# Expert outputs summed in a chain, the beginning of an image in another order, and the scan's state summed by TensorE

## What was changed

In the scan, VectorE no longer adds the decayed state and the new part. TensorE leaves the accumulation of the new part open, waits for GpSimd's decayed state, adds it with an identity matmul into the same PSUM region, and ScalarE copies the sum to the state. At the beginning of an image, the first two units' projections and convolutions are placed ahead of and between the tiles of step sizes, the softplus of the second half is cut in two, and the running sums are split two cuts at a time. Among the experts, ScalarE copies the tile's gates and makes the first expert's product; VectorE adds the other seven in a chain of scalar-tensor-tensor operations; GpSimd no longer sums halves. GpSimd's addition of the next image's position no longer waits for the weighing.

```diff
 # TensorE, the scan
                         for half in range(2):
-                            ins = mm(px[half * DS:(half + 1) * DS, XS:XS + P], btok[j][:],
-                                     xd[j][:, 1, half * P:(half + 1) * P], start=True, stop=True, skip_group_check=True)
-                        ins.then_inc(state_mm, 1)
+                            mm(px[half * DS:(half + 1) * DS, XS:XS + P], btok[j][:],
+                               xd[j][:, 1, half * P:(half + 1) * P], start=True, stop=False, skip_group_check=True)
+                        pe.wait_ge(hd_ready, HEAD + m + 1)
+                        mm(px[:, XS:XS + P], ident[:], hd[j], start=False, stop=True, skip_group_check=True).then_inc(state_mm, 1)
 # ScalarE, the scan: keep_state(i, 0, m) after the gate's tanh, keep_state(i, 1, m + 1) after the next decay_exp
+                def keep_state(i, j, m):
+                    act.wait_ge(state_mm, HEAD + m + 1)
+                    af(state[i][:, 1 - j, :], px[:, XS:XS + P], ACT.Copy).then_inc(state_ready, 1)
 # VectorE, the scan
-                    def update_state(i, j, m):
-                        dve.wait_ge(state_mm, HEAD + m + 1)
-                        dve.wait_ge(hd_ready, HEAD + m + 1)
-                        v.tensor_tensor(state[i][:, 1 - j, :], hd[j], px[:, XS:XS + P], ALU.add).then_inc(state_ready, 1)
...
 # VectorE, the beginning: these lines now stand behind the convolutions of units 0 and 1
-                for half in range(2):
-                    step_bias(half, b)
-                softplus(0, b)
-                softplus(1, b)
-                for half in range(2):
-                    scale_factors(half, b)
-                    for cut in (2 * half, 2 * half + 1):
-                        split_sums(cut, b)
+                step_bias(0, b)
+                softplus(0, b, 0, len(LOG1P))
+                step_bias(1, b)
+                softplus(1, b, 0, len(LOG1P) // 2)
+                scale_factors(0, b)
+                split_sums((0, 1), b)
+                softplus(1, b, len(LOG1P) // 2, len(LOG1P))
+                scale_factors(1, b)
+                split_sums((2, 3), b)
...
 # ScalarE, the beginning: the parts of two cuts, and one copy of 96 rows for two of 32
+                for cut in cuts:
+                    act.wait_ge(cum_mm, b * CUTS + cut + 1)
+                    af(cum[0:96, cut * CT:(cut + 1) * CT], (pyy, pd)[cut % 2][0:96, :], ACT.Copy).then_inc(cum_high, 1)
+                for cut in cuts:
+                    act.wait_ge(cum_rest, b * CUTS + cut + 1)
+                    af(cum[0:96, cut * CT:(cut + 1) * CT], cr[cut % 2], ACT.Copy).then_inc(cum_mid, 1)
+                for cut in cuts:
+                    act.wait_ge(cum_low, b * CUTS + cut + 1)
+                    af(cum[64:96, cut * CT:(cut + 1) * CT], cr[cut % 2][64:96, :], ACT.Copy).then_inc(cum_ready, 1)
...
 # VectorE, the experts
-                def weigh(h, e, s):
...
-                    v.tensor_tensor(mix[h][:], (px, pd)[h][:].rearrange("c (e n) -> c e n", e=NE),
-                                    gate.unsqueeze(2).broadcast_to([P, NE, P]), ALU.mult).then_inc(weighed, 1)
-                def quarter(h, e):
...
+                def weigh(h, e):
+                    dve.wait_ge(first_ready, e + 1)
+                    for r in range(1, NE):
+                        if r > 1:
+                            dve.wait_ge(chain_step, e * (NE - 2) + r - 1)
+                        ins = v.scalar_tensor_tensor(expert_sum[h], (px, pd)[h][:, r * P:(r + 1) * P], gate_row[h][:, r:r + 1],
+                                                     expert_sum[h], ALU.mult, ALU.add)
+                        ins.then_inc(chain_step if r < NE - 1 else weighed, 1)
 # ScalarE, the experts; the order is weigh_first(h, e - 2), copy_tile(h, e) for each tile e
+                def copy_tile(h, e, s):
+                    act.wait_ge(expert_mm, HEAD + e - 1)
...
+                    af(xst[h], brf[1][:, cols], ACT.Copy).then_inc(xst_ready, 1)
+                    act.wait_ge(weighed, HEAD + e - 1)
...
+                    af(gate_row[h], gate, ACT.Copy).then_inc(row_copied, 1)
+                def weigh_first(h, e):
+                    act.wait_ge(expert_mm, HEAD + e + 1)
+                    act.wait_ge(comb_mm, HEAD + e - 1)
+                    act.wait_ge(row_copied, e + 1)
+                    af(expert_sum[h], (px, pd)[h][:, 0:P], ACT.Copy, scale=gate_row[h][:, 0:1]).then_inc(first_ready, 1)
```

More of the change, by code:

```diff
@@ L144, in hybrid_kernel @@
         cum = sb("cum", [P, L + UT], BF16)
+        lower = sb("lower", [P, 1])
         sums = sb("sums", [P, 8])
@@ L172, in hybrid_kernel @@
                .rearrange("c (s e) -> c s e", e=NE) for i in range(4)]
-        half_sum = [y4[i][:].rearrange("c j (e n) -> c (j e) n", n=P) for i in range(2)]
-        quarter_sum = [y.rearrange("c (e n) -> c e n", n=P) for y in (inside[:, 0, :], inside[:, 1, :])]
+        expert_sum = [y4[i][:, 0, 0:P] for i in range(2)]
+        gate_row = [y4[i][:, 1, 0:NE] for i in range(2)]
         C = slice(DS, P)
@@ L227, in hybrid_kernel @@
             ("power_copied", "powers_in", "factors_ready", "split_step", "factors_split", "branch_normed"))
-        factors_mm, quarter_step = sem("factors_mm"), sem("quarter_step")
+        factors_mm, chain_step, row_copied = sem("factors_mm"), sem("chain_step"), sem("row_copied")
         proj_in, experts_in = sem("proj_in"), sem("experts_in")
@@ L234, in hybrid_kernel @@
         skip_made = sem("skip_made")
+        past_cleared, lower_set = sem("past_cleared"), sem("lower_set")
         sums_dve, sums_step = sem("sums_dve"), sem("sums_step")
@@ L246, in hybrid_kernel @@
             ("proj_copied", "squares_ready", "rstd_ready", "k_ready", "q_ready", "xst_ready"))
-        ln_ready, half_ready, quarter_ready, x_copied, x_tap0, bc_tap0 = (sem(n) for n in
-            ("ln_ready", "half_ready", "quarter_ready", "x_copied", "x_tap0", "bc_tap0"))
+        ln_ready, first_ready, x_copied, x_tap0, bc_tap0 = (sem(n) for n in
+            ("ln_ready", "first_ready", "x_copied", "x_tap0", "bc_tap0"))
         dtx_ready, lna_ready, cum_ready, acc_ready, xbc_ready, mix_ready = (sem(n) for n in
@@ L384, in _ @@
         def _(pool):
-            head_start(pool, (staged, hd_ready, half_ready))
+            head_start(pool, (staged, hd_ready))
             pool.memset(ones[:], 1.0)
@@ L463, in _ @@
                 with pool.Fori(0, L // (2 * P)) as s2:
-                    e = pool.snap(b * (L // P) + s2 * 2)
                     rows = bass.ds(s2 * ROWS, ROWS)
@@ L470, in _ @@
                             pool.wait_ge(local_mm, (b + 1) * LOCAL_PE)
+                            pool.wait_ge(xp_ready, (b + 1) * SLABS + s2)
                         else:
                             pool.wait_ge(row_added, b * SLABS + s2 + 2)
-                        pool.wait_ge(weighed, HEAD + e + h + 1)
-                        pool.wait_ge(quarter_ready, HEAD + e + h - 1)
-                        pool.tensor_tensor(half_sum[h], mix[h][:, 0:4, :], mix[h][:, 4:8, :], ALU.add).then_inc(half_ready, 1)
+                        pool.tensor_tensor(sv[:], epsy[:], epsy[:], ALU.mult).then_inc(image_begun, 1)
                         if h == 0:
@@ L495, in project_steps @@
                 for i in range(NBR):
-                    weights, out = w_in[:, i, 616:648], px[i * 32:(i + 1) * 32, (t % 2) * TT:(t % 2 + 1) * TT]
+                    weights, out = w_in[:, i, 616:648], pyy[i * 32:(i + 1) * 32, (t % 2) * TT:(t % 2 + 1) * TT]
                     rows = slice(t * TROW, (t + 1) * TROW)
@@ L544, in _ @@
                 pe.wait_ge(out_ready, HEAD + b * (L // P))
+                pe.wait_ge(staged, HEAD + (b * (NG + 1) + 1) * NBR)
+                project_x(0, 0, (0, 1), x_mm)
+                project_x(0, 0, (2,), bc_mm)
                 for t in range(NT):
@@ L551, in _ @@
                         turn_steps(t - 1)
+                    if t == 1:
+                        pe.wait_ge(x_copied, HEAD + b * (CONVS + 1) + 1)
+                        project_x(1, 0, (0, 1), x_mm)
+                        pe.wait_ge(bc_copied, HEAD + b * CONVS + 1)
+                        project_x(1, 0, (2,), bc_mm)
                 pe.wait_ge(steps_copied, (b + 1) * NT)
                 turn_steps(NT - 1)
-                pe.wait_ge(staged, HEAD + (b * (NG + 1) + 1) * NBR)
-                project_x(0, 0, (0, 1), x_mm)
-                project_x(0, 0, (2,), bc_mm)
                 for half in range(2):
@@ L609, in _ @@
                 spread_decays(0, 0)
[L610 to L613, removed]
                 turn_and_pair(0, 0, b * SILUS, b * AHEAD, b * (NG * NBR))
@@ L835, in combine @@
                 def combine(h, e, s):
-                    pe.wait_ge(quarter_ready, HEAD + e + 1)
+                    pe.wait_ge(weighed, HEAD + e + 1)
                     pe.wait_ge(out_ready, HEAD + e - 1)
@@ L842, in combine @@
```

(133 more changed lines are left out.)

## The program it belongs to

```python
def _mamba(u, Wi, cw, Alog, dtb, Dp, nw, Wo):          # for each of 4 scan orders
    zxbcdt = u @ Wi
    z, xBC, dt = zxbcdt[..., :DIN], zxbcdt[..., DIN:DIN + CONVCH], zxbcdt[..., DIN + CONVCH:]
    xBC = silu(conv1d_depthwise(xBC, cw))               # 4 taps along the scan
    dt = softplus(dt + dtb)
    dA = exp(dt * -exp(Alog))
    def step(h, inp):                                   # h: 8 heads x 32 x 64
        h = dA_t * h + (dt_t * x_t) * B_t
        y = einsum('bhdn,bn->bhd', h, C_t)
    ...
# experts, for every token
expert_out = einsum('bnd,edc->bnec', x, expert_w) + expert_b      # 8 experts, 128 x 128
out = sum over the two chosen experts of gate * expert_out
```

## Baseline

| | us |
|---|---|
| median of 3 runs | 9296.41 (9294.48 to 9303.95) |
| the profiled execution, its own time | 9306.26 |
| span of the profiled execution | 9304.4 |
| VectorE (DVE) busy in the span | 8049.0 (87%) |
| TensorE (PE) busy, matmuls | 7641.9 (82%) |
| ScalarE (ACT) busy | 5104.6 (55%) |
| GpSimd (POOL) busy | 1489.2 (16%) |

### Profiler output for the unedited kernel

The page is one execution under the profiler, slowest core; times in us unless marked ns, Lnnn a source line. Parts: engine busy times, 40 slices in busy tenths (PEclk is TensorE's granted clock), DMA queues, the critical chain, the costliest instruction groups (busy, mean ns, idle before and its releaser), DMA issues.

```text
span 9304.4 us, 203706 instructions
## 1 busy us (share of the span) xinstructions
PE 7641.9 (82%) x58428; PEld 4734.3 (51%) x58428; DVE 8049.0 (87%) x14655; ACT 5104.6 (55%) x12218; POOL 1489.2 (16%) x2378
## 2 busy tenths in 40 slices
PE   5888778887788877888778887788877888778887
PEld 3655345553455534655345553455534655355553
DVE  6999679996799967999679996799967999679996
ACT  5666246652566525665256652566525665256652
POOL 1111111111111121111211112111121110211102
PEclk9999899998899989999899998899988999899998
DMA  1000000000000000000000000000000000000000
GB/s 36 2 2 9 22 15 2 2 9 23 14 2 2 9 24 14 2 2 9 24 14 2 2 9 25 13 2 2 10 25 12 2 2 12 23 12 2 2 13 23
DMA packets 153927, 101.29 MB, mean 11 GB/s; under 512 B 102529, under 2 KB 137097, under 8 KB 150793
## 3 DMA queue, kind: packets, MB, share of 16 engines
q1 hardware_dynamic: 153096, 93.07, 3.4%
HBM read 67.40 MB, written 25.62 MB: 10 GB/s over the span
## 4 chain that ended last, share of the span: by engine, by line
DVE 49%; issue 27%; PE 17%; DVEq 4%; ACT 2%; POOL 0%; ACTq 0%; SPq 0%; DMA 0%; POOLq 0%
DVE arena L1204 12%; DVE mix L1276 5%; DVE wide L1245 4%; DVE arena L1215 4%; DVE xd L1263 3%; DVE wide L1243 3%; DVE zg L1299 3%; PE px L745 3%; DVE state L1282 2%; PE pd L830 2%; DVE gm L1260 2%; DVE arena L1339 2%; PE px L503 1%; DVE mix L1516 1%; DVE mix L1166 1%
## 5 line engine op out<-in xcount | busy, mean ns | idle before, releaser
L1204 DVE SCALAR_TENSOR_TENSOR arena<-pre,conv_w,arena 128x256 f32<-128x256 f32 x4752 | 2160.9, 509 | 37.2 <-ACT arena L917 32.9
L439 POOL TENSOR_TENSOR arena<-state,dec 128x128 f32<-128x128 f32 x1024 | 508.8, 505 | 5762.1 <-DVE state L1282 5285.7
L982 ACT ACTIVATE ebuf<-pd 128x1024 f32<-128x1024 f32 x1032 | 1054.6, 1022 | 496.0 <-DVE mix L1276 496.0
L1276 DVE SCALAR_TENSOR_TENSOR mix<-ebuf,gm 128x1024 f32<-128x1024 f32 x1024 | 1247.6, 1218 | 0.0
L536 PE MATMUL px<-ust,w_in 128*128 128x256 f32 x3216 | 886.6, 387 | 0.0
L662 PE MATMUL pyy<-mix,xd 128*32 128x128 f32 x16384 | 660.7, 279 | 227.4 <-DVE mix L1276 227.3
L581 PE MATMUL pd<-shared,cum 128*128 128x512 bf16 x2064 | 621.0, 383 | 155.1 <-DMA shared<-cum_dram 155.1
L1263 DVE TENSOR_TENSOR xd<-pt,wd 128x512 f32<-128x512 f32 x1024 | 697.3, 681 | 0.0
L536 PEld LDWEIGHTS px<-ust,w_in 128*128 128x128 f32 x3216 | 620.8, 194 | 87.4 <-issue 0.4
L662 PEld LDWEIGHTS pyy<-mix,xd 128*32 128x32 f32 x16384 | 385.7, 109 | 520.4 <-DVE mix L1276 361.9
L977 ACT ACTIVATE btok<-pt 128x64 f32<-128x64 f32 x1032 | 219.5, 213 | 738.1 <-PE pt L593 738.0
(11 more groups left out here) (255 smaller groups left out, 15464.9 us busy)
## 6 DMA issues: line engine op xcount, KB each, us to landing
arena<-in_x SPq DMA_DIRECT2D x9, 2048.0 KB, 9.1
shared<-cum_dram SPq DMA_DIRECT2D x1032, 6.0 KB
zg<-in_x SPq DMA_DIRECT2D x64, 256.0 KB, 2.9
out<-br SPq DMA_DIRECT2D x128, 128.0 KB, 1.7
shared<-pairs_dram SPq DMA_DIRECT2D x8, 1024.0 KB, 5.2
power_dram<-power SPq DMA_DIRECT2D x512, 1.0 KB
cum_dram<-cum SPq DMA_DIRECT2D x24, 192.0 KB, 2.1
shared<-local_dram SPq DMA_DIRECT2D x8, 576.0 KB, 3.4
```

What stands on the lines that cost most here:

```text
L982: af(ebuf[:].rearrange("c h t -> c (h t)"), pd[:], ACT.Exp).then_inc(ebuf_ready, 1)
L1204: ins = v.scalar_tensor_tensor(o, pre[k % 2][:, t, r:r + UT], conv_w[:, i, t, r:r + 1], o, ALU.mult, ALU.add)
L1276: v.scalar_tensor_tensor(mix[j][:], ebuf[:], 1.0, gm[j][:].unsqueeze(1).broadcast_to([P, NH, P]), ALU.min, ALU.mult).then_inc(mix_ready, 1)
```

## Expected

VectorE was taken to bound the scan and the experts; at an image's beginning VectorE and ScalarE alternate. 9296 - 145 (scan) - 170 (beginnings) + 35 (experts) gave about 9015 us, between 8840 and 9160; faster 0.88.

## On the chip

The kernel now needs 1.7% more time.

The changed kernel takes 9457.95 us (median of 4 runs, 9434.60 to 9475.42) where the kernel before took 9300.18 us in the same comparison (9294.48 to 9304.71): a ratio of 1.0168, with a 95% interval from 1.0145 to 1.0192. It is slower by about 157 us.

The account below looks back on a forecast made before the run.

Parts of the forecast that it names:

- The scan: Scan of all eight images: half of the VectorE saving counted, 0.28 us x 512 units, about -145 us.
- The state's move by itself: Scan: two state additions of 279 ns leave VectorE, 0.56 us a unit, of which half, 0.28 us, was counted.
- A unit of 13.2 us: Scan: the assumed time of a unit before; both engines' work was put at about 12.3 us after the change.
- The experts: Expert tiles: 3.3 us against 3.2, with about 0.4 us of idle VectorE behind a gate-row copy; +35 us over 256 tiles.
- The seven chained operations: Expert tiles, VectorE: seven operations of 128 columns at 0.37 us each, 2.6 us, plus 0.28 to finish.
- The beginning: Each image's beginning: taps fill a wait, paired cuts overlap, first softplus starts earlier; some 21 us less per image, -170 us.
- The taps: Image's beginning: 18 convolution taps of 510 ns, 9 us, put into the wait for the steps.
- The way to the other side: TensorE's wait for decayed state adds 0.4 us a unit, chained operations take 0.5 us each; near 9400 us; slower 0.09.

## Review

### Why the prediction was wrong

The prediction was 9015 us, between 8840 and 9160, faster than before; the kernel takes 9457.95 us, slower by 157. Two costs make the loss: the scan loop's code on TensorE is fetched anew at each return (about 130 us), and VectorE waits for ScalarE between expert tiles (about 122 us). What was gained, 62 us at the images' beginnings and about 46 in the scan (0.10 us in each unit away from a return), is less than either. Of what lies between the forecast and the profiled execution, 238 us are in the scan, 108 at the beginnings and 87 among the experts.

- **The scan, forecast -145 us, measured +93.** This is the step that failed. It weighed busy times and the new chain of waits, and took TensorE's program to cost nothing. The identity matmuls add eight instructions to each of a body's eight units, and the loop's body grew from 1751 to 1815 instructions (counted in the compiled programs, 64 bytes each). In the trace TensorE's code comes in packets of 16 KB, 256 instructions. The body of before lay in seven such blocks (10.01 to 16.85, counted in blocks from the program's start). In the second image 18 packets come from the image's start to 1466.3 us, which, counted in order, are blocks 0 to 17, one further than the body reaches, and the next one comes at 2048.7 us, behind the scan: no packet comes while the loop goes round. The new body (10.26 to 17.35) touches eight, nine with the one ahead, and nine packets come in every pass. TensorE stands for about 2.6 us, and then its clock is at the lower level for some us. The Trainium skill, "Runtime: NRT & Kernel Launch", section "Instruction fetch mechanics", states that TensorE's instruction memory is 128 KiB, refilled in blocks of 16 KiB, and that a taken branch to a target outside the current window of two pages waits for its fetch. The packets of 16 KB agree with that, and so do seven blocks and one ahead that stay held; the window of two pages does not fit TensorE here, since a body of seven blocks returned without a packet. The kernel of before with nothing but 160 fulfilled waits (80 instructions) ahead of its loop, so that the unchanged body lies in eight blocks (10.32 to 17.16), went from 9302.33 to 9486.80 us, with the same 606 packets. With the state added by VectorE again, and all else as changed, the packets went back to 174 and the time to 9371.19 us. With the identity matmuls kept, but the body made 128 instructions shorter by leaving out half of the sums of squares, so that it lies in seven blocks (10.26 to 16.85), there were 174 packets and no pause, and the kernel took 9250.13 us; of the 208 us that it lies under the changed kernel, 60 to 70 are the work left out, by the 0.15 us of a unit.
- **What the return costs.** From one unit to the next at the return lie 13.56 us before and 16.23 us after, worked out from the starts of the gates' products in the trace: 2.67 us, 48 times, 128 us. The pause (2.6 us) and the slow clock behind it come to more, but VectorE and ScalarE had pauses of their own at the return before.
- **The state's move by itself, forecast -0.28 us a unit, measured -0.10.** Away from the return, a unit went from 11.67 to 11.57 us. The 0.56 us of two additions were durations; the next operation of VectorE starts 0.19 us after the start of an addition (1508.12 to 1508.31 us in the trace of before), so 0.38 us left its path. TensorE's waits for VectorE went from 28.8 us an image to 0.8, and TensorE, with some 0.7 us more in a unit, became the limit: with half of the sums of squares left out on TensorE alone, the units away from the return got 0.15 us shorter. A unit of 13.2 us, from which the forecast started, was too long for the same reason: the durations of VectorE's operations in the second image's scan add up to 13.16 us a unit, but they overlap. The two starts in the trace of before:

```profile
1508.12 0.28 DVE L1282 TENSOR_TENSOR state<-arena,px 128x128 f32<-128x128 f32 x1
...
1508.31 0.68 DVE L1299 SCALAR_TENSOR_TENSOR zg<-zg,pz 128x512 f32<-128x512 f32 x1
```

- **The experts, forecast +35 us, measured +122.** The mechanism was named: ScalarE's first product stands behind a copy that waits for the tile before. It was mis-sized. The idle time was 0.56 and 0.87 us by turns, not 0.4, and a tile had taken 3.05 us, not 3.2: 3.57 against 3.05, 0.52 us for 256 tiles, 133 us. The seven chained operations were estimated at 2.6 us and take 2.67. With only ScalarE's order changed, so that the product goes ahead of that copy, the kernel took 9333.74 us and the experts as long as before the change (3.06 us a tile): the chain of seven and the 0.47 us of idle time that every other tile still has cost together what the four operations cost that they replaced.
- **The beginning, forecast -170 us, measured -62.** The pairs of cuts overlap as forecast. But the second half's steps come later: its last operation before the sums (L1218, before L1172) starts 54 us after the end of the image before, where it was 44 us, since it now waits for the taps, for the steps' copies behind ScalarE's convolution work, and for the first pair of cuts. About 10 us of the gain in an image were given back so, and 8 of the forecast 21 were left. The taps were priced too high as well: 18 of them keep VectorE busy for 7.5 us (3.86 and 3.64 us for nine), not 9. This is read from the timelines; no run changed the beginning alone. Some lines of either timeline show it, after (the image before ended at 2396.2 us) and before (1204.5 us):

```profile
2450.36 0.69 DVE L1218 TENSOR_TENSOR mix<-wd,small 128x512 f32<-128x512 f32 x1
...
2461.80 2.19 ACT L907 ACTIVATE cum<-wide 32x1024 bf16<-32x1024 f32 x2 [0.19 <-DVE wide L1240]
```

```profile
1248.70 0.69 DVE L1172 TENSOR_TENSOR mix<-wd,small 128x512 f32<-128x512 f32 x1
...
1275.67 1.05 ACT L903 ACTIVATE cum<-wide 32x1024 bf16<-32x1024 f32 x1 [1.28 <-DVE wide L1192]
```

From there to the last copy of a cut it is 13.6 us now (2450.36 to 2463.99), with two of the four cuts still to be split, and was 28.0 us (1248.70 to 1276.72), with all four.

- **The way to the other side** was named with about this end, 9400 us, but by another mechanism: no unit waits for the decayed state, and the chained operations take 0.38 us each, not 0.5. By its own terms it ends higher, near 9450 us: 0.4 us in 512 units and 0.13 us more in each of 1792 chained operations are some 440 us on top of the forecast. That this is close to the measured time is luck, since neither term was seen.

### What to carry to other kernels

Before instructions are added to a long loop, count its body and see in how many 16 KB blocks it lies: here a body in seven blocks went round without a packet and one in eight did not, so that 64 more instructions in the body, or 80 ahead of it, cost about 130 us, and the instruction queue's line on the page shows it at once. Price an operation that leaves an engine by the distance of starts, not by its duration, and look which engine is next: 0.38 us of VectorE were worth 0.10 here. In an engine's program, work that the next stage waits for belongs ahead of a copy that waits for the stage before.

### What the runs showed that had not been expected

A loop's place in the program is worth 1.4 to 2% here: the same body, 80 instructions further on, gives 432 more packets (606 against 174, nine for each of 48 further passes) and 184 us, of which at most 55 are the added instructions themselves. And a pause of TensorE costs twice: after standing 2.55 us it worked at the lower clock level from 1485.4 to 1488.8 us, and between the first and the last gate product of the scans that level stands for 201 us in all in the changed kernel, where it was 10 us before and none with the shorter body.
